# Skip bias of one row tile in four: added by POOL in SBUF in place of TensorE's bias product

### Which function is being tuned?

```python
h = jnp.maximum(_layernorm(x, axis=-1), 0.0)
...
q = (x @ Wq + bq).reshape(n, H, C)      # in the layer, x is h
k = (x @ Wk + bk).reshape(n, H, C)
v = (x @ Wv + bv).reshape(n, H, C)
e = (edge_attr @ We).reshape(-1, H, C)
alpha = jnp.sum(q[dst] * (k[src] + e), axis=-1) / jnp.sqrt(jnp.float32(C))
# softmax of alpha over the edges of one dst node
out = jax.ops.segment_sum((v[src] + e) * alpha[:, :, None], dst, num_segments=n)
out = out.reshape(n, HC)
out = out + x @ Ws + bs
...
x = x + out
```

### Which lines change?

The bias product is left out for row tile 2 of each group (the first of the second pair). In its place POOL adds the skip bias, loaded once onto all 128 rows, to that tile of `x_in` in place. It may do so once the tile has been normalised, which the semaphore of the second pair tells (it is counted up after the group's fourth tile); VectorE's addition of the second pair waits for POOL. In POOL's pass n the addition for group n+1 stands between rstd of group n+2 and the scatter. `nodes` gives 128 rows and four tiles, or 112 and three for the last group.

```diff
+    BS_IN_X = 2
...
+        bs_all = sb("bs_all", [P, D])
...
+            def add_skip_bias(n):
+
+                p, _ = nodes(n == FULL)
+                pool.wait_ge(s_normed[1], n + 1)
+                rows = x_in[n % XR][0:p, BS_IN_X, :]
+                pool.tensor_tensor(rows, rows, bs_all[0:p, :], ALU.add).then_inc(s_x_bs, 1)
...
                     gather(n + AHEAD)
                 if n + AHEAD - 1 < TILES:
                     rstd_of(n + AHEAD - 1)
+                if n == 0:
+                    pool.wait_ge(s_bs, 16)
+                    add_skip_bias(0)
+                if n + 1 < TILES:
+                    add_skip_bias(n + 1)
                 for m in weighed_in(n - 1):
...
+            act.dma_start(bs_all[:, :], bs[:].partition_broadcast(P)).then_inc(s_bs, 16)
...
                 dve.wait_ge(s_mm[pair], n + 1)
+                if pair:
+                    dve.wait_ge(s_x_bs, n + 1)
                 rows = x_in[n % XR][0:p, 2 * pair:2 * pair + count, :]
...
+                    in_x = 2 * pair + k == BS_IN_X
                     for c in range(KC):
-                        pe.matmul(at, hT_low[pair][:, k, c, 0:p], w_qs[0][:, c, D:2 * D],
-                                  start=False, stop=False)
-                    done = pe.matmul(at, ones2[:, 0:p], bias2[:, 2 * D:3 * D], start=False, stop=True)
+                        done = pe.matmul(at, hT_low[pair][:, k, c, 0:p], w_qs[0][:, c, D:2 * D],
+                                         start=False, stop=in_x and c == KC - 1)
+                    if not in_x:
+                        done = pe.matmul(at, ones2[:, 0:p], bias2[:, 2 * D:3 * D], start=False, stop=True)
```

More of the change, by code:

```diff
@@ L316, in build @@
         s_y = sem2("y_pair_ready")
+        s_bs = sem("skip_bias_loaded")
+        s_x_bs = sem("x_with_skip_bias")
         s_k = sem("k_ready")
```

### What did one profiled run look like?

The page is one execution under the profiler, slowest core; times in us unless marked ns, Lnnn a source line. Parts: engine busy times, 40 slices in busy tenths (PEclk is TensorE's granted clock), DMA queues, the critical chain, the costliest instruction groups (busy, mean ns, idle before and its releaser), DMA issues.

```text
span 884.9 us, 17675 instructions
## 1 busy us (share of the span) xinstructions
PE 844.1 (95%) x6415; PEld 798.1 (90%) x6415; DVE 792.9 (90%) x1852; ACT 540.9 (61%) x1152; POOL 600.7 (68%) x508
## 2 busy tenths in 40 slices
PE   0899999999999999999999999999999999999993
PEld 0799999999999999999999999999999999999983
DVE  4688889999999899899999998999999989999982
ACT  1566766666666666666666666666666666666620
POOL 4655647777677677776777777767767777677455
PEclk9999999999999999999999999999999999999997
DMA  7345555566666666676666667676677666667554
GB/s 201 138 143 193 196 161 182 171 208 186 181 199 188 189 191 183 204 196 183 196 195 198 191 185 212 192 184 203 198 189 194 188 206 193 186 206 194 142 95 51
DMA packets 74323, 161.34 MB, mean 182 GB/s; under 512 B 14057, under 2 KB 39772, under 8 KB 74236
## 3 DMA queue, kind: packets, MB, share of 16 engines
q1 hardware_dynamic: 44186, 109.74, 38.8%
q0 software_dynamic: 28352, 48.89, 24.1%
q10 hardware_dynamic: 1698, 1.58, 0.6%
HBM read 98.29 MB, written 64.30 MB: 184 GB/s over the span
## 4 chain that ended last, share of the span: by engine, by line
PE 87%; DVE 4%; issue 2%; POOL 2%; DMA 1%; ACT 1%; ACTq 0%; DVEq 0%; SPq 0%; POOLq 0%
PE ps_y L1165 20%; PE ps_y L1170 10%; PE ps_kv L1180 9%; PE ps_hT L1153 9%; PE ps_y L1172 5%; PE ps_kv L1202 5%; PE ps_kv L1185 5%; PE ps_q L1180 5%; PE ps_sums L1211 5%; PE ps_hT_edge L1125 4%; PE ps_q L1185 3%; PE ps_kv L1205 2%; PE ps_e L1143 2%; PE ps_q L1190 1%; PE ps_kv L1194 1%
## 5 line engine op out<-in xcount | busy, mean ns | idle before, releaser
L520 POOL DMA_INDIRECT x_edge<-in_x,tile_rows x196 | 205.4, 1048 | 179.6 <-PE ps_e L1143 125.9
L647 ACT ACTIVATE normed<-x_in,shift,rstd 128x256 f32<-128x256 f32 x391 | 221.5, 591 | 0.0
L1165 PE MATMUL ps_y<-w_qs_high,hT_high 128*128 128x256 f32 (+1 forms) x782 | 218.5, 302 | 0.0
L1165 PE MATMUL ps_y<-w_qs_low,hT_high 128*128 128x256 f32 (+1 forms) x782 | 202.4, 281 | 0.0
L534 POOL DMA_INDIRECT out_rows<-final,tile_rows x98 | 160.3, 1636 | 34.3 <-issue 20.7
L868 DVE TENSOR_TENSOR hT_low<-ps_hT,hT_high 128x512 fp32r<-128x512 f32 x196 | 133.7, 682 | 31.8 <-ACT hT_high L667 30.8
L1170 PE MATMUL ps_y<-w_qs_high,hT_low 128*128 128x256 f32 (+1 forms) x782 | 155.6, 280 | 0.0
L512 POOL TENSOR_TENSOR rstd<-var_eps,minus_half 128x6 f32<-128x6 f32 x98 | 133.0, 1357 | 31.0 <-DVE var_eps L890 25.9
L1165 PEld LDWEIGHTS ps_y<-w_qs_high,hT_high 128*128 128x128 f32 (+1 forms) x782 | 147.8, 189 | 0.0
L1165 PEld LDWEIGHTS ps_y<-w_qs_low,hT_high 128*128 128x128 f32 (+1 forms) x782 | 147.7, 189 | 0.0
L905 DVE TENSOR_TENSOR x_in<-ps_y,x_in 128x512 f32<-128x512 f32 x196 | 133.1, 679 | 13.5 <-PE ps_y L1172 12.0
(11 more groups left out here) (160 smaller groups left out, 1786.1 us busy)
## 6 DMA issues: line engine op xcount, KB each, us to landing
x_in<-in_x SPq DMA_DIRECT2D x97, 512.0 KB, 6.1
out_rows<-x_in SPq DMA_DIRECT2D x97, 512.0 KB, 3.1
dst_row<-dst_table SPq DMA_DIRECT2D x98, 64.0 KB, 5.2
x_edge<-in_x,tile_rows POOLq DMA_INDIRECT x196
e_in<-in_edge_attr,tile_rows POOLq DMA_INDIRECT x98
out_rows<-final,tile_rows POOLq DMA_INDIRECT x98
final<-dst_table SPq DMA_DIRECT2D x7, 56.0 KB
x_in<-in_x SPq DMA_DIRECT2D x1, 336.0 KB, 5.8
```

Source lines behind the costliest of these rows:

```text
L520: pool.indirect_dma_start(out=to, out_offset=None, in_=table[:, :], in_offset=bass.IndirectOffsetOnAxis(ap=tile_rows[:, n, k:k + 1], axis= ...
L647: done = act.activation(normed[0:p, j, :], x_in[n % XR][0:p, j, :], ACT.Relu, scale=rstd[r][0:p, 2 + j:3 + j], bias=shift[r][0:p, 2 + j:3 ...
L1165: pe.matmul(at, hT[pair][:, k, c, 0:p], w_qs[part][:, c, D:2 * D], start=c == 0 and part == 0, stop=False)
```

### What were the times without the change?

| | |
|---|---|
| median of three runs | 888.47 us (886.58 to 889.02) |
| profiled execution: time, span | 886.92 us, 884.9 us |
| busy, PE (matmul) | 844.1 us, 95% |
| busy, DVE | 792.9 us, 90% |
| busy, POOL | 600.7 us, 68% |
| busy, ACT | 540.9 us, 61% |
| mean granted TensorE clock | 0.992 |
| additions to `x_in` (two for each of 98 groups), first and last start | 36.9 us, 852.2 us |
| chain that ended last | PE 87%, DVE 4%, POOL 2%, ACT 1% |

### What was expected?

TensorE, busy 95% of the span, was taken to bound the loop before the change. Added ring time of 204, 7 and 4 us gave 888 + 215 = 1103 us, stated as 1100, range 1060 to 1150.

### What happened to the run time?

The kernel now needs 23.1% more time.

The kernel with the change takes 1093.18 us (median of four runs, 1091.1 to 1093.82), against 887.88 us before: ratio 1.2311, 95% interval 1.2289 to 1.2333, slower by 205 us. The profiled execution spans 1092.0 us.

The account below looks back on a forecast made before the run.

Parts of the forecast that it names:

- a ring of 10.8 us in passes with a scatter: POOL, VectorE and ScalarE wait on each other without overlap: 10.8 us per group against 8.4 before, in about 85 passes.
- 9.0 us without: The same closed chain of waits in the 12 passes that have no scatter: 9.0 us each.
- from the start of `shift`: VectorE's shift to the end of ScalarE's fourth tile, read from the earlier trace: 407.80 to 410.56, 2.76 us.
- three gathers and rstd: POOL's gathers and rstd, read from the earlier trace as 400.19 to 405.38: 5.15 us per group.
- the scatter 1.64: POOL's scatter, in a forecast term running from rstd's end to the scatter's end, 405.38 to 407.22: 1.84 us.
- 204, 7 and 4: Added us: 204 for about 85 passes with a scatter, 7 for 12 without, 4 for last passes with two.
- the addition as a term of the ring: POOL's new addition per group: 0.55 us, estimated from twice a 0.293 us 128x128 pass; 0.2 us off moves 20.
- 0.2 for hand-overs: Passing work between engines in each group's chain of waits: estimated 0.2 us.
- TensorE's saving: 98 dropped bias products worth 11 us, not gained because TensorE has 8.3 us of work in 10.8.
- a falling clock: A granted clock that falls in TensorE's new pauses would push the time above the range; no size given.
- The way to the other side: POOL's wait met on arrival, its 1.26 us idle hides the addition, TensorE's 11 us show: 877 us; chance faster 0.03.

### Why was the prediction right on the time, and wrong on the addition?

**The main cause: a ring of waits through three engines.** POOL's new wait for ScalarE's fourth tile of group n+1 stands behind the rstd of group n+2, on which, by way of VectorE's `shift` and ScalarE's edge rows, that fourth tile depends. So one turn of POOL, VectorE, ScalarE and POOL again takes 10.78 us in passes with a scatter, where a pass took 8.4, and the kernel goes from 888 to 1093 us. Three kernels show it: the wait alone, with no addition behind it, took 1093.8 us; the addition with its wait one group later in POOL's program took 888.8 us; with wait and addition moved behind the scatter, so that the scatter fills the waiting, it was 933.8 us, with turns of 8.8 us.

**The forecast** was 1100 us, range 1060 to 1150, by a ring of 10.8 us in passes with a scatter and 9.0 us without. Measured were 10.78 and 8.82 us. Its terms, forecast and measured: from the start of `shift` (VectorE's instruction behind rstd) to the end of the fourth tile 2.76 and 2.75 us; three gathers and rstd 5.15 and 5.07 us (the two times that the forecast names for them, 400.19 and 405.38, are 5.19 us apart, so its sum is 10.84); the scatter 1.64 and 1.66 us. These three had been read from the trace of before, and work that is merely put in a chain kept its length. By VectorE's additions, 82 turns with a scatter brought 197 us, the first twelve without one 8 us and the last three 1 us, where the forecast had 204, 7 and 4; it came out 9 us too high by that.

**The step that failed: the addition as a term of the ring.** The forecast gave it 0.55 us, called it the widest term, and said that 0.2 us more or less would move the sum by 20 us. The addition took 0.72 us, and leaving it out altogether moved nothing (1093.2 and 1093.8 us). What stands in the ring is the time from the release of POOL's wait to the start of the next indirect DMA: 0.98 us with the addition, 1.00 us without it, where a count on a semaphore stood in its place. The forecast's 0.2 for hand-overs, 0.55 for the addition and 0.2 before the scatter made 0.95 us by luck. The trace of before had the hint, with neither an addition nor a count behind the wait (start us, duration us, in brackets the wait before it):

```profile
407.32 0.38 PE L1143 MATMUL ps_e<-ident,e_in 128*128 128x128 f32 x2
407.74 0.38 ACT L660 ACTIVATE eT_high<-ps_e 128x256 fp32r<-128x256 f32 x1 [1.72 <-PE ps_e L1143]
408.49 1.06 POOL L520 DMA_INDIRECT x_edge<-in_x,tile_rows  x1 [1.27 <-PE ps_e L1143]
```

POOL's first gather started 0.79 us after TensorE's transpose that released it had ended (407.70 to 408.49 us), while ScalarE, released by the same transpose, started 0.04 us after it. The profile's spans on POOL are rough, and so is the length read for this piece of the ring; the equal times with and without the addition do not hang on it.

The Trainium skill, Perfetto Trace Analysis, section "DMA Instruction — SWDGE (GPSIMD)", puts a semaphore wait, a move to the execution FIFO and the start on the DSPs ahead of what such an instruction does. The trace agrees that time passes between release and start: 1.00 us with the wait alone.

**TensorE's saving.** The forecast said that the 11 us of TensorE's 98 products would not be gained, as TensorE has slack in a turn of 10.8 us. That was right: with the product kept beside the addition the kernel took 1092.9 us, the same. It feared a falling clock as the way above its range. The mean granted clock fell, from 0.992 to 0.955, and matmuls of one group took 320 ns in place of 302, but TensorE still had room. The saving itself is real: the product left out of the kernel before, with nothing in its place, gave 878.3 us, 9.2 of the 11 us. One pass in each seven, of 9.08 us, did not get shorter by it.

**The way to the other side was priced too low.** The forecast said that if POOL's wait were met on arrival, POOL's idle 1.26 us would hide the addition and 877 us would result. With the wait met on arrival it was 888.8 us, no gain. POOL's idle time did hide the addition on POOL: its gap ahead of the first gather had a median of 1.15 us with the product left out and no addition, and of 0.43 us with the addition, and three passes in seven took the same 8.17 or 8.18 us either way. The fault is that the addition was priced on POOL alone. Two VectorE instructions of the softmax that ran beside it were held, in two passes of each seven: `keep` (a comparison, 56x129) took 0.74 us where it takes 0.19 without the addition, `seg_sum` (a scan, 56x128) 0.82 where it takes 0.47, 12.5 us in all; TensorE's weight loads then waited 11.8 us for VectorE's `hT_edge_low` (the low parts of the edge rows), 2.7 us without the addition. The loss lies in the same passes: those at these two places of each seven were 11.1 us longer in all than with the product left out and no addition, all others together 0.4 us shorter. That fits the 10.5 us between 878.3 and 888.8; no run moved the addition away from those two instructions, so the cause of this part is read from traces and not tested by an edit. It is no matter of VectorE's total work: with 26 us of it taken away and the addition left, the kernel took 884.2 us, and `keep` was still 0.70 us long.

The Trainium skill, SBUF — State Buffer, section "SBUF: two separate sides", says that GpSimd and VectorE share a pair of ports, and that either a GpSimd instruction, or a VectorE instruction in a two-port mode or (against a GpSimd instruction that reads SBUF) with two SBUF inputs, takes it as an exclusive lock for the whole instruction, so that the other one blocks. The trace agrees in that all twelve `keep` beside an addition ended 0.08 to 0.10 us after the addition did, and all thirteen `seg_sum`, with two SBUF inputs, 0.28 us after it. `keep` has one input, and no row tells the mode that it ran in. In two of the twelve passes the record of `keep` begins 0.34 to 0.36 us ahead of the addition's, while rstd ran on POOL, and it still ended behind the addition (1.18 us long); which of the two held it until then, no run separates.

### What carries over to other kernels?

Before a wait is put into an engine's program, follow what it waits for back to what this same engine has just produced: where the producer's chain starts in the instruction ahead of the wait, the lookahead between the engines is gone, and the pass becomes, as here, the sum of that chain and of everything that stands between wait and next product. Such a ring can be priced from the trace of before by adding durations along it, and it is opened by consuming one pass later, or shortened by putting independent work ahead of the wait. Work moved to GpSimd is to be priced on VectorE as well, by what runs beside it.

### What did the hardware show unexpectedly?

- POOL's indirect scatter started 0.98 to 1.00 us after the release of a wait ahead of it, whether or not a 0.72 us addition stood between (a gather 0.97 and 0.90 us, and 0.79 us in the kernel before); where nothing was waited for, the gap behind the instruction ahead was mostly 0.2 to 0.4 us.
- POOL's addition of 128x256 float32 took 0.72 us; the 128x128 pass of another kind from which it was estimated took 0.293 us.
- VectorE's `var_eps`, an instruction on 128x6, took 358 ns on average in the changed kernel and 177 ns before. In the changed kernel it falls into POOL's scatter (506.60 us, scatter from 505.90), before it did not; with the scatter moved ahead of wait and addition it fell into the first gather and took 277 ns. No run isolates why.
- VectorE's addition to `x_in`, with one input in PSUM, took 683 ns beside a POOL addition and 678 ns elsewhere, where `keep` went from 0.19 to 0.74 us.
